# Routed expert blocks: 22 of one expert, or 16 of one expert and 3 of two halves

## The edit

There are 19 routed blocks now. The first 16 hold rows of one expert each, as before. What does not fit a whole block of an expert within these 16 goes into halves of 128 rows; two halves, which may belong to two experts, make one of the last three blocks. The routing arithmetic computes the number of whole blocks and halves of each expert, and the shift of the rows that move to a half. For each of the six halves SP copies the expert's weights from where they are in SBUF to a fixed place in SBUF (`split_up` in the memory of `rows` and `xh`, `split_down` in that of `w2_raw`), and TensorE reads the last three blocks' weights there, with 128 columns per up matmul. `xsort` and the rows that are zeroed in it shrink from 44 to 38 tiles, and GpSimd waits for the slots only ahead of the first scatter.

```diff
-NBLK = N0 + R - 1
+NSPLIT = R // 2
+NBLK = N0 + NSPLIT
+NUSE = N0 + 2 * NSPLIT
...
+        def split_up(k):
+
+            if k < 4:
+                own = rows[:].rearrange("p c r -> p (c r)").bitcast(F16)[:, k * 4 * FF:(k + 1) * 4 * FF]
+            else:
+                own = xh[:, (k - 4) * 4 * FF:(k - 3) * 4 * FF]
+            return own.rearrange("p (w q f) -> p w q f", w=2, q=2)
...
-            loop(sp, NBLK // 2, load_pair, peel=0, start=2)
+            half_expert = [sp.alloc_register(f"half_expert{k}") for k in range(2 * NSPLIT)]
+            sp.wait_ge(S["blocks_known"], 1)
+            sp.wait_ge(S["w_lo"], NHALF)
+            sp.wait_ge(S["w2_hi"], R)
+            sp.wait_ge(S["w2_lo"], R)
+            sp.wait_ge(S["x_done"], NCH)
+            sp.wait_ge(S["f_b"], 2 * N0)
+            sp.load(half_expert, expert[0:1, N0:NUSE])
+            for i in range(2, NBLK // 2):
+                load_pair(i)
+                if i - 2 < 2 * NSPLIT:
+                    k = i - 2
+                    e = sp.snap(half_expert[k], min_val=1, max_val=E - 1)
+                    sp.dma_start(split_up(k).rearrange("p w q f -> p (w q f)"),
+                                 w13h[:, bass.ds(e, 1)].rearrange("p o w q f -> p (o w q f)")).then_inc(S["split_in"], 16)
+                    sp.dma_start(split_down(k).rearrange("p q f d -> p (q f d)"),
+                                 w2_sb[:, bass.ds(e - 1, 1)].rearrange("p o q f d -> p (o q f d)")
+                                 ).then_inc(S["split_in"], 16)
+            load_rows(NBLK - 1, 0)
...
-            pool.wait_ge(S["slots"], 1)
             pool.wait_ge(S["ident_in"], 16)
...
             grown_queries(0)
+            pool.wait_ge(S["slots"], 1)
             scatter(0)
...
+            dve.tensor_reduce(wholes, off.rearrange("p e (j k) -> p e j k", k=2)[:, :, :, 1], AX_X, ALU.add)
+            link(dve.tensor_reduce(halves, off, AX_X, ALU.add), "router")
...
+            link(dve.scalar_tensor_tensor(left, taken, -2.0, halves, ALU.mult, ALU.add), "router")
+            link(dve.tensor_tensor_scan(left_to, cc("one7"), left, 0.0, ALU.mult, ALU.add), "router")
...
+            link(dve.tensor_tensor(moved, eq, halves.unsqueeze(1).broadcast_to([P, NCH, R]), ALU.is_ge), "router")
+            link(dve.tensor_tensor(moved, moved, shift.unsqueeze(1).broadcast_to([P, NCH, R]), ALU.mult), "router")
+            link(dve.tensor_tensor(eq, eq, moved, ALU.add), "router")
...
+            def up_split(n, u, half):
+                pe.wait_ge(S["split_in"], 16 * 2 * 2 * NSPLIT)
+                pe.wait_ge(S["xs_hi"], n + 1)
+                pe.wait_ge(S["xs_lo"], n + 1)
+                wait(pe, S["f_silu"], 2 * (N0 + n) + half - 1)
+                wait(pe, S["f_h"], 2 * (N0 + n) + half - 1)
+                for w in range(2):
+                    for k in range(2):
+                        cols = slice((2 * half + k) * P, (2 * half + k + 1) * P)
+                        for t in range(BT):
+                            tok, to = slice(t * P, (t + 1) * P), slice(k * BW + t * P, k * BW + (t + 1) * P)
+                            own = split_up(BT * (n - N0) + t)
+                            wt = [own[:, w, part, cols] for part in range(2)]
+                            last = split_product(PS[:, 2 + 4 * half + w, to], wt[0], wt[1],
+                                                 xsh[:, u, tok], xsl[:, u, tok])
+                    last.then_inc(S["f_" + "ab"[w]], 1)
...
-            def routed(n):
+            for n in range(1, N0):
                 u = n % 2
                 turn_rows(n + 1, 1 - u, (n + 1) // 2)
                 up_routed(n, u, e[n], 0)
                 up_routed(n, u, e[n], 1)
                 down_routed(n - 1, 1 - u, e[n - 1])
...
+            for n in range(N0, NBLK):
+                u = n % 2
+                if n + 1 < NBLK:
+                    turn_rows(n + 1, 1 - u, (n + 1) // 2)
+                up_split(n, u, 0)
+                up_split(n, u, 1)
+                if n == N0:
+                    down_routed(N0 - 1, 1 - u, e[N0 - 1])
+                else:
+                    down_split(n - 1, 1 - u)
+            down_split(NBLK - 1, 0)
```

More of the change, by code:

```diff
@@ L63 @@
                   ("rank", P), ("ones", P), ("cum", P), ("suffix", P), ("expand", P), ("grow", P), ("cmask", CG),
-                  ("scan0", R * NCH), ("one7", R), ("order", R), ("fill", NCH), ("blk", NBLK)]:
+                  ("scan0", R * NCH), ("one7", R), ("order", R), ("fill", NCH), ("blk", NUSE)]:
     COLS[_name] = (_at, _at + _n)
@@ L96, in constants @@
     put("order", (R - np.arange(R))[None])
-    put("fill", (BW * np.arange(NCH))[None])
-    put("blk", np.arange(NBLK)[None])
+    put("fill", (P * np.arange(NCH))[None])
+    put("blk", np.concatenate([np.arange(N0), np.arange(2 * NSPLIT)])[None])
     put("hmask", head_of(k) == np.arange(H)[None])
@@ L194, in build @@
         slot_i = sb("slot_i", [P, NCH], I32)
-        expert = sb("expert", [1, NBLK], I32)
+        expert = sb("expert", [1, NUSE], I32)
         ids = sb("ids", [P, NTILE], I32)
@@ L218, in build @@
         off = W.take([P, R, NCH])
-        bcmp = W.take([1, NBLK, R - 1])
-        bsum = W.take([1, NBLK])
-        nblk = W.take([P, 3, R])
+        moved = W.take([P, NCH, R])
+        bcmp = W.take([1, NUSE, R - 1])
+        bsum = W.take([1, NUSE])
+        share = W.take([P, 11, R])
+        wholes, halves, whole_from, whole_to, first, last_, taken, left, left_to, left_from, shift = (
+            share[:, k, :] for k in range(11))
         zf = W.take([P, NCH, H])
@@ L262, in build @@
         elb_now = C.take([P, 2, P])
-        assert C.at <= 1024 + NTILE * ROW
-        C.again(1024 + NTILE * ROW)
+        LATER = max(C.at, 1024 + NTILE * ROW)
+        C.again(LATER)
         lbS = C.take([P, 3, NCH // CG * P], BF16)
@@ L269, in build @@
         late = C.at
-        C.again(1024 + NTILE * ROW)
+        C.again(LATER)
         squares = C.take([P, 2, D])
         oT = C.take([P, 2, D])
-        assert C.at <= 1024 + NTILE * ROW + 3 * NCH // CG * P // 2
+        assert C.at <= LATER + 3 * NCH // CG * P // 2
         C.again(late)
@@ L334, in half_of, with split_down @@
             return n - first if 0 <= n - first < NHALF else None
+        def split_up(k):
[4 more added lines that the diff above has]
+            return own.rearrange("p (w q f) -> p w q f", w=2, q=2)
+        def split_down(k):
+            return w2_raw.rearrange("p e f d -> p (e f d)").bitcast(F16)[:, k * 2 * FF:(k + 1) * 2 * FF].rearrange(
+                "p (q f d) -> p q f d", q=2, f=FB)
         block = ctx.enter_context(nc.Block())
@@ L469, in _ @@
                              x_sb[:, n * BT:(n + 1) * BT, :]).then_inc(S["base_out"], 16)
-            loop(sp, NBLK // 2, load_pair, peel=0, start=2)
+            half_expert = [sp.alloc_register(f"half_expert{k}") for k in range(2 * NSPLIT)]
[17 more added lines that the diff above has]
+            load_rows(NBLK - 1, 0)
             for u in range(2):
-                sp.wait_ge(S[f"y_out{u}"], 16 * BT * (NBLK // 2))
+                sp.wait_ge(S[f"y_out{u}"], 16 * BT * ((NBLK + 1 - u) // 2))
             sp.wait_ge(S["base_out"], 16 * N0)
@@ L789, in _ @@
             loop(act, NBLK // 2 - 1, routed, peel=2)
-            hidden_hi(N0 + NBLK - 1, 1)
-            y_copy(NBLK - 2, 0, NBLK // 2 - 1)
-            y_copy(NBLK - 1, 1, NBLK // 2 - 1)
+            sorted_hi(NBLK - 1, 0)
+            hidden_hi(N0 + NBLK - 2, 1)
+            y_copy(NBLK - 3, 0, NBLK // 2 - 1)
+            hidden_hi(N0 + NBLK - 1, 0)
+            y_copy(NBLK - 2, 1, NBLK // 2 - 1)
+            y_copy(NBLK - 1, 0, NBLK // 2)
         @block.vector
@@ new lines, in _ @@
+            link(dve.tensor_reduce(halves, off, AX_X, ALU.add), "router")
+            dve.tensor_tensor(off, incl, tt, ALU.subtract)
+            link(dve.tensor_tensor_scan(whole_to, cc("one7"), wholes, 0.0, ALU.mult, ALU.add), "router")
+            link(dve.tensor_tensor(whole_from, whole_to, wholes, ALU.subtract), "router")
+            link(dve.tensor_scalar(share[:, 4:6, :], share[:, 2:4, :], float(N0), -float(N0), ALU.min, ALU.add), "router")
+            link(dve.tensor_tensor(taken, last_, first, ALU.subtract), "router")
@@ new lines, in _ @@
+            link(dve.scalar_tensor_tensor(left, taken, -2.0, halves, ALU.mult, ALU.add), "router")
+            link(dve.tensor_tensor_scan(left_to, cc("one7"), left, 0.0, ALU.mult, ALU.add), "router")
+            dve.scalar_tensor_tensor(off, first.unsqueeze(2).broadcast_to([P, R, NCH]), float(BW), off, ALU.mult, ALU.add)
+            link(dve.tensor_tensor(left_from, left_to, left, ALU.subtract), "router")
+            dve.tensor_scalar(halves, last_, float(BW), None, ALU.mult)
+            link(dve.tensor_scalar(taken, left_from, float(2 * NSPLIT), -float(NSPLIT * BW + BW), ALU.is_ge, ALU.mult), "router")
@@ L910, in _ @@
```

(33 more changed lines are left out.)

## The program it belongs to

```python
x  = L0_attn_x                      # 2 x 2048 x 128, so 4096 tokens
xn = layernorm(x)
# routing: expert 0 always, and for each token the best of the other seven
other = top_k(softmax(xn @ Wr.T)[:, 1:], 1) + 1
gates = the two probabilities, normalised to sum to 1
for e in range(8):                  # hidden size 512
    h = silu(xn @ W1[e].T) * (xn @ W3[e].T)
    ffn += gates[:, e:e+1] * (h @ W2[e].T)
out = x + attention(xn) + ffn
```

## Baseline

| | value |
|---|---|
| median of three executions | 348.15 us |
| profiled execution, its own time | 348.75 us |
| span of the profile | 346.9 us |
| TensorE matmul busy | 316.1 us, 91% |
| VectorE / ScalarE / GpSimd busy | 269.6 / 219.1 / 243.9 us |
| chain that ended last: TensorE's share | 75% |
| DMA, first queue | 23.07 MB, 25.1% of 16 engines |
| DMA, software queue | 7.95 MB, 13.5% of 16 engines |
| TensorE busy from 260 to 320 us | 60.0 us |
| last scatter on GpSimd begins | 340.08 us |

### Its profile

One profiled execution on the slowest core, in us unless ns is written; L12 is line 12 of the kernel. 1 busy time (PEld: TensorE's weight loads), 2 busy tenths in 40 slices (PEclk: granted clock), 3 DMA queues, 4 the chain that ended last, 5 costly groups with the idle time before them and its releaser, 6 DMA issues.

```text
span 346.9 us, 14234 instructions
## 1 busy us (share of the span) xinstructions
PE 316.1 (91%) x5230; PEld 264.1 (76%) x5230; DVE 269.6 (78%) x581; ACT 219.1 (63%) x474; POOL 243.9 (70%) x292
## 2 busy tenths in 40 slices
PE   0799998899999999999999999999999999999960
PEld 0699665566666776767788999998999999999950
DVE  4994580799999998889847999988777777777730
ACT  2445988566665665555565777655777777777740
POOL 6352071699999999999959999920087777777773
PEclk9999999999999999999999999999999999999995
DMA  8689059223454321222143111111254455555332
GB/s 225 206 325 290 2 139 256 70 73 95 134 137 114 82 72 49 64 62 75 45 127 149 36 42 31 30 30 46 64 66 63 63 68 72 65 65 67 34 32 23
DMA packets 47257, 32.01 MB, mean 92 GB/s; under 512 B 12502, under 2 KB 44886, under 8 KB 46902
## 3 DMA queue, kind: packets, MB, share of 16 engines
q1 hardware_dynamic: 39270, 23.07, 25.1%
q0 software_dynamic: 7504, 7.95, 13.5%
q10 hardware_dynamic: 432, 0.28, 0.3%
HBM read 18.10 MB, written 13.19 MB: 90 GB/s over the span
## 4 chain that ended last, share of the span: by engine, by line
PE 75%; POOL 9%; issue 4%; ACT 3%; DVE 1%; DMA 1%; POOLq 1%; DVEq 0%; ACTq 0%
PE PS L1050 72%; POOL out L598 3%; POOL small L583 2%; PE PS L1094 1%; PE PS L1237 1%; POOL xsort L493 1%; POOL C L547 1%; DMA k_scr<-C 1%; POOL C L535 1%; ACT Z L646 1%; POOL C L553 1%; POOLq L127 1%; POOL rows L586 0%; ACT Z L619 0%; DVE F L997 0%
## 5 line engine op out<-in xcount | busy, mean ns | idle before, releaser
L598 POOL DMA_INDIRECT out<-F,ids x44 | 68.2, 1551 | 45.1 <-DVE ids L987 30.7
L1050 PE MATMUL PS<-C 64*32 64x64 f32 (+3 forms) x2816 | 82.2, 263 | 5.1 <-issue 2.2
L1050 PEld LDWEIGHTS PS<-C 64*32 64x32 f32 (+3 forms) x2816 | 56.7, 117 | 28.9 <-issue 14.6
L997 DVE TENSOR_TENSOR F<-F,PS 128x512 f32<-128x512 f32 x76 | 51.5, 685 | 22.4 <-PE PS L1050 17.5
L749 ACT ACTIVATE F<-PS 128x512 f32<-128x512 f32 x76 | 45.4, 597 | 27.9 <-PE PS L1050 26.7
L1050 PE MATMUL PS<-C,W 128*128 128x256 f16 (+1 forms) x534 | 62.3, 273 | 0.0
L1050 PEld LDWEIGHTS PS<-C,W 128*128 (+1 forms) x534 | 52.6, 99 | 6.2 <-issue 0.4
L1003 DVE TENSOR_TENSOR F<-F 128x512 f16<-128x512 f32 x76 | 52.8, 705 | 4.4 <-ACT F L754 1.6
L754 ACT ACTIVATE F<-F 128x512 f16<-128x512 f32 x76 | 47.1, 628 | 13.7 <-DVE F L997 13.7
L694 ACT ACTIVATE C<-PS 128x512 f32<-128x512 f32 x64 | 38.2, 597 | 22.8 <-PE PS L1050 20.4
L1050 PE MATMUL PS<-xh,W 128*128 (+1 forms) x256 | 44.8, 273 | 0.8 <-ACT rows L725 0.4
(11 more groups left out here) (135 smaller groups left out, 543.4 us busy)
## 6 DMA issues: line engine op xcount, KB each, us to landing
F<-w SPq DMA_DIRECT2D x8, 512.0 KB
xsort<-C POOLq DMA_DIRECT2D x1, 2860.0 KB, 9.0
C<-xsort SPq DMA_DIRECT2D x22, 130.0 KB
x_sb<-x SPq DMA_DIRECT2D x8, 256.0 KB, 5.4
k_scr<-C SPq DMA_DIRECT2D x8, 256.0 KB, 3.9
C<-k_scr SPq DMA_DIRECT2D x32, 64.0 KB
out<-x_sb SPq DMA_DIRECT2D x16, 128.0 KB, 1.8
C<-elb_scr SPq DMA_DIRECT2D x30, 64.0 KB, 2.2
```

Source lines behind the costliest of these rows:

```text
L598: pool.indirect_dma_start(out, bass.IndirectOffsetOnAxis(ap=ids[:, k:k + 1], axis=0), ysb[:, n % 2, t, :], None, compute_op=ALU.add).then_ ...
L997: dve.tensor_tensor(silu[:, half, :], silu[:, half, :], PS[:, 3 + 4 * half, :], ALU.mult).then_inc(S["f_h"], 1)
L1050: return pe.matmul(out_, lhsT, rhs, start=start, stop=stop)
```

## Measured

The edit saved 3.5% of the run time.

| | before | changed |
|---|---|---|
| median | 348.66 us (10 executions) | 336.46 us (9 executions) |
| ratio, 95% interval | | 0.9646 [0.9629, 0.9662] |
| profiled execution, its own time | 348.75 us | 337.75 us |
| span of the profile | 346.9 us | 335.9 us |
| TensorE matmul busy | 316.1 us, 91% | 303.9 us, 90% |

The change takes 12.3 us off: 348.66 x (1 - 0.9646), by the interval 11.8 to 12.9 us. One changed execution showed a lower granted TensorE clock (0.965) and took 342.40 us; the ratio leaves it out.

A forecast was written before the change was run, and what follows sets the result against it. The prediction took TensorE to bound the kernel where the change acts. From 348.15 us it took 12.6 for three blocks, added 1.1 for short matmuls and 0.5 for scatters behind the copies: 337.2 us, between 334.5 and 341.5 us.

The forecast's parts named there:

- Three periods of 4.19 us, 12.6 us off: Routed stage on TensorE: each left-out block is worth a whole 4.19 us period; three of 22 save 12.6 us.
- 1.1 us back, because 48 matmuls of 128 columns should take 3.0 us where 24 of 256 take 2.63 us: Up product of two-half blocks on TensorE: shorter matmuls add 0.37 us a block, 1.1 us in three.
- The copies fit, and cost 0.5 us at most likely: DMA beside the routed blocks: 4.7 MB of copies want 18 us of some 45 us; slower scatter landing allowed 0.5 us.
- The strongest argument against the gain: Copies delay accumulating scatters, stopping ScalarE, then TensorE some 2 us at each of six; ends near 349.5 us; chance of slower 0.06.
- The longer routing arithmetic is free: VectorE routing: some eleven added small operations, about 4 us, cost nothing because VectorE then stands idle for 8.62 us.
- The tail behind the last matmul keeps its length: Kernel end: the left-out blocks' six GpSimd scatters go with them, so the tail's length is unchanged.
- The starting value of 348.15 us: Time of the kernel before, 348.15 us, from which the prediction's sum starts.

## Review

### Why the prediction was right

The main cause: TensorE bounds the routed blocks, 4.19 us each, and three of 22 are gone. The kernel before with just its last three blocks left out took 336.61 us, ratio 0.9650 [0.9623, 0.9677], and the whole change took 336.46 us, 0.9646 [0.9629, 0.9662]. The prediction said 337.2 us, between 334.5 and 341.5 us. Its terms one by one:

- *Three periods of 4.19 us, 12.6 us off.* Right. The period of a whole block after the change is the same 4.19 us, with the copies under way.
- *1.1 us back, because 48 matmuls of 128 columns should take 3.0 us where 24 of 256 take 2.63 us.* The mechanism was right, the size wrong: they take 2.69 us, 0.06 us more a block. With this shape in all 22 blocks the kernel before took 1.2 us more, not 8.1 us. The step that failed was to take twice the time of an isolated piece of the chain, 24 matmuls in 1.50 us. Such a piece holds the end of its last matmul, which nothing overlaps. A piece of 48 took 3.96 us and the up product in it 2.63 us, so 24 such matmuls in a stream take 1.33 us, 56 ns each, and 48 take 2.7 us. The same rows held the right answer. Besides, the kernel's end waits for only the first of the three such blocks; the other two run beside the last scatters, which take longer.
- The Trainium skill, "TensorE: Matmul & The Clock Gate", section "Wait — 56ns, not 53.3ns?", gives 55.6 ns from start to start for 128 columns at the faster clock; 2.69 us / 48 = 56 ns, at a granted clock of 1.00, agrees. The Trainium skill, "TensorE: Matmul & The Clock Gate", section "Back-to-back issue gap", gives some 81 ns where each matmul has its own weight load; by that the up product of 48 would take 3.9 us, an estimate from its figure, and the trace disagrees, since every matmul here has its weight load.
- *The copies fit, and cost 0.5 us at most likely.* They cost nothing that shows. With every copy made twice the kernel took 335.68 us, and without copies, the weights read at fixed places, 336.27 us. TensorE had matmuls in 42.00 of 42.00 us of the routed stage in all three. The estimate that the copies want 18 us of the DMA engines was too high: five of them, 5.32 - 1.33 = 3.99 MB, added 25.8% of 42 us, 10.8 us, so six take about 13 us.
- The strongest argument against the gain, that the copies hold up the accumulating scatters until TensorE stops, is refuted by the same runs, up to DMA engines 96% busy. (Its price of 349.5 us is a little over its own sum, 337.2 + 6 x 2 = 349.2 us.) The Trainium skill, "DMA: Bandwidth & Descriptors", section "Queues, rings and completion order", says that a DMA engine takes packets in turn from the queues that have work. The runs agree as far as they go: large copies on one queue did not keep the scatters of the other from their pace, 21 in 42 us with either amount.
- *The longer routing arithmetic is free.* Right, though it is fourteen operations more, not eleven: VectorE's idle time behind it fell from 8.62 to 4.23 us, and what follows began no later.
- *The tail behind the last matmul keeps its length.* Not quite: from the end of the last matmul to the end of the span it is 10.3 us before and 11.6 us after. What ends last is not that matmul but GpSimd's scatters, eight in a row. From the last matmul that the end waits for, it is 346.9 - 324.10 = 22.8 us before and 335.9 - 312.18 = 23.7 us after. Most of the 0.9 us lies behind the start of the last scatter: 346.9 - 340.08 = 6.8 us before, 335.9 - 328.27 = 7.6 us after. All five kernels with 19 blocks show 7.6 to 7.7 us there, the two with 22 blocks 6.8 to 6.9 us. With 19 blocks the last one falls on the other output buffer; whether that is why was not tried.
- *Missed: 0.84 us in which TensorE stood still* ahead of a down product at the end of the first expert. The gap is gone after the change, and with it the end of a matmul that nothing overlapped: the same 48 matmuls take 1.0 us less. The gap stands right behind the load of the experts' numbers into TensorE's registers. The trace has this load: 2.20 us for 22 numbers before, 1.30 us for 16 after. The four kernels that load 22 stand still for 0.76 to 0.88 us, the three that load 16 not at all. So the shorter load is the likely cause; a kernel that differs in this alone was not tried.

Sum along the chain in the two profiles, from the start of the first expert to the end: -12.6 for the three periods, -1.0 for the stand-still, +0.1 for the short matmuls and +0.9 for the tail, together -12.6 us; the measured ratio gives -12.3 us (-11.8 to -12.9). That the stand-still and the tail, neither of them in the prediction's sum, cancel is luck. The prices of the short matmuls and of the copies, 1.6 us in all where 0.1 us shows, made the forecast saving 11.0 us. The starting value of 348.15 us, 0.5 us under the later median, took part of that back, and the forecast time is 0.7 us too slow.

What the prediction did not ask is what the copies are for. With the same halves, no copies and the experts' weights addressed through registers, the kernel took 344.51 us; with no copies and fixed addresses (the halves' experts fixed as 1 to 6, whatever the routing says) 336.27 us. So 8 of the 12.3 us hang on fixed addresses, about 1 us of them at the stand-still, which comes back with the load of 22 numbers, and the rest in the last three blocks. Through registers, each weight address needed one more instruction, 32 in an up product of 48, and the up products of the last three blocks took 3.90, 4.16 and 4.43 us in place of 2.69 us. With 16 such instructions in 48 matmuls, both halves of one expert, they took 2.69 us. The trace of the slow kernel has these instructions 0.124 us apart where they follow one another without a pause. That is more than 1.5 matmuls of 56 ns (84 ns), and less than three (168 ns).

### What to carry to other kernels

Where one engine is busy throughout a stage, count its periods: work left out there is worth its whole period, and DMA beside it is free as long as that engine's rows show no wait. Look at the engine that comes next, too: where nothing held GpSimd here its scatters began 1.85 us apart, 3.7 us for the two of a block, so a TensorE period of 4.19 us could shrink by some 0.5 us (an estimate from these two) before GpSimd set the pace. Price a new shape from the difference of two pieces in a stream, never from an isolated piece. Weights addressed through registers are as fast as fixed ones while the matmuls behind each address last longer than the instruction that sets it, 0.124 us here; with short matmuls and many addresses, a copy to a fixed place by an idle DMA queue can pay for itself many times over.

### What the hardware showed that was not expected

- 128-column matmuls, each with its own weight load, stream at 56 ns each; 48 of them took 2.69 us, 0.06 us more than 24 of 256 columns.
- Register-addressed matmuls slowed to 96 ns each (4.62 us for 48) with two extra instructions per three matmuls. Such an instruction begins 0.124 us after the one before it at the soonest, in all seven traces. The first slow block suffered least (3.90 us, then 4.16 and 4.43 us).
- Loading 22 numbers into TensorE's registers took 2.20 to 2.24 us, loading 16 took 1.29 to 1.30 us. With 22, TensorE ran out of matmuls for 0.76 to 0.88 us.
- Copies from SBUF to SBUF ran beside accumulating scatters at 256 GB/s in all, with the DMA engines 96% busy, without a wait on TensorE.
